# The streamed packed-weight stage with tiles normalised ahead, and the up bank's rescaling behind the third group on ScalarE instead of VectorE

### Which function is being tuned?

```
def _L0_ffn_ref(x, gate_up_packed, gate_up_scales, down_packed, down_scales):
    w_gu = _dequant_fp4(gate_up_packed, gate_up_scales, GROUP_SIZE)      # one scale per 128 inputs
    w_down = _dequant_fp4(down_packed, down_scales, GROUP_SIZE)
    gate_up = jnp.einsum('bsh,oh->bso', x, w_gu)
    gate, up = (gate_up[..., :I], gate_up[..., I:])                       # I = 1408
    h = jax.nn.silu(gate) * up
    y = jnp.einsum('bsi,hi->bsh', h, w_down)
    rms = jnp.sqrt(jnp.mean(y * y, axis=-1, keepdims=True) + EPS)
    return y / rms
def _quant_weight(w):                                                     # three matrices of the last layer
    scale = jnp.mean(jnp.abs(w)) + EPS
    wq = jnp.clip(jnp.round(w / scale), -1.0, 1.0)
    return (wq, scale)
def _fp8_quant_dequant(x):                                                # the context of the layer before it
    scale = FP8_E4M3_MAX / jnp.maximum(jnp.max(jnp.abs(x)), EPS)
    ...
x = x + jnp.tanh(g_xattn[0]) * _L0_xattn_ref(_layernorm(x), ...)          # stage 1
x = x + jnp.tanh(g_ffn[0]) * _L0_ffn_ref(_layernorm(x), ...)              # stage 2: the change
x = x + jnp.tanh(g_xattn[1]) * _L1_xattn_ref(_layernorm(x), ctx_2048, ...)# stages 3 and 4
x = x + jnp.tanh(g_ffn[1]) * _L1_ffn_ref(_layernorm(x), ...)
```

### Which lines change?

The next block's tiles 0 and 1 are normalised before the first update, into two buffers, tiles 2 and 3 one update earlier than before. The matrices come in pieces through a ring of five slots, each piece loaded twice: once for the sums (four inside the block, four in the turnover) and once to be rounded. Casting and clamping change places: ScalarE makes whole numbers in bfloat16, VectorE clamps them into `tern`. Half the context is quantised in the second and third turnovers, half in the last block's tail; its last subtraction is GpSimd's alone. The root operations for the next layer's statistics are done once per block (`deviations`), and the largest deviation comes from a centred copy that GpSimd makes. ScalarE rescales the up bank behind the third step.

```diff
-IN_HIDDEN = 3
+SLOTS2 = 5
+EARLY_SUMS = 4
+SUM_AFTER = (1, 3, 5, 7)
+LARGEST_IN_HIDDEN = ((0, 1, 2, 3), (), (), ())
+LARGEST_BEFORE = ((4, 5), (), (), ())
+LARGEST_AFTER = ((6, 7), (), (), ())
+QUANTISED = (((), ()), ((0,), (1,)), ((2,), (3,)), ((4, 5), (6, 7)))
...
# GpSimd
         def rms(n):
...
-            pool_rsqrt(core, pool, x2_step, n, out_mean_var[:, 1:2], x2_ve, x2_guess, x2_work, core.x2_rs[:, n:n + 1])
+        def centre(n):
+            pool.tensor_scalar(centred[:], core.resid[:, n, :], core.x2_mean_var[:, n, 0:1], None, ALU.subtract)
...
+        def deviations(b):
+            pool_rsqrt(core, pool, x2_step, b, core.x2_mean_var[:, tiles, 1], ..., core.x2_rs[:, tiles], BT)
...
-                if not last and f == F2 - 2:
-                    low(b, 0)
+            if not last:
+                low(b, 0)
+                low(b, 1)
+            for p in QUANTISED[b][0]:
+                context(p)
             for t in range(BT - 1):
                 rms(BT * b + t)
+                centre(BT * b + t)
+                if not last and t < 2:
+                    low(b, t + 2)
...
# ScalarE
+            act.activation(junk[:], piece, ACT.Abs, accum_out=part_abs[:, p:p + 1]).then_inc(abs_done, 1)
...
-                if k == 0:
-                    scale_up(b, f)
+                    scale_up(b, f, k)          # k in (0, 2)
...
+                if not last and k == KT - 1 and f in SUM_AFTER:
+                    sum_part(b, SUM_AFTER.index(f))
-                for part in range(BT):
-                    sum_part(b, part)
...
+            high(b, 0)
+            high(b, 1)
+            sum_part(b, 4)
+            sum_part(b, 5)
+            square(BT * b)
+            evacuate(b, 0)
+            sum_part(b, 6)
+            sum_part(b, 7)
+            high(b, 2)
+            for p in range(3):
+                keep_signs(b, p)
+            square(BT * b + 1)
+            evacuate(b, 1)
+            high(b, 3)
+            for p in range(3, 6):
+                keep_signs(b, p)
+            square(BT * b + 2)
+            evacuate(b, 2)
+            for p in range(6, PIECES):
+                keep_signs(b, p)
+            evacuate(b, 3)
...
# TensorE
-                down(b, 1, 0, 4)
+                down(b, 1, 0, 6)
                 pe.wait_ge(all_abs_done, b + 1)
                 pe.matmul(ps_limit[:, 0:1], core.ones[:], all_abs, start=True, stop=True).then_inc(limit_mm, 1)
-                down(b, 1, 4, F2)
+                down(b, 1, 6, F2)
...
# VectorE
-                    if k == 2:
-                        scale_up_late(b, f)
...
-                if last and f >= F2 - IN_HIDDEN:
-                    context(f - (F2 - IN_HIDDEN))
             if last:
+                for p in QUANTISED[b][0]:
+                    context(b, p)
                 for t in range(BT):
                     mean_square(BT * b + t)
                     finish(BT * b + t)
-                    for p in range(IN_HIDDEN, PIECES)[2 * t:2 * t + 2]:
-                        context(p)
+                    for p in QUANTISED[b][1][t:t + 1]:
+                        context(b, p)
+                    reach(BT * b + t)
                 continue
-            all_parts(b, ALU.add, BT * (b + 1), BT)
+            normalise(b, 0)
+            normalise(b, 1)
+            for p in LARGEST_BEFORE[b]:
+                largest_part(p)
+            for p in QUANTISED[b][0]:
+                context(b, p)
             mean_square(BT * b)
             finish(BT * b)
-            normalise(b, 1)
+            normalise(b, 2)
+            all_sums(b)
             threshold(b)
-            for p in range(3):
-                ternary(b, p)
+            round_piece(b, 0)
+            reach(BT * b)
+            round_piece(b, 1)
+            clamp(b, 0)
...
```

More of the change, by code:

```diff
@@ L50 @@
 CH = I4 // D
-MAXIMA_READY = 6
-PREPARED = 12
+MAXIMA_READY = 3
+PREPARED = 9
 XS = 2.0 ** 11
@@ L208, in stage1 @@
     var_done = sem("var_done")
[L209 to L212, removed]
+    guess_step = sem("guess_step")
+    newton_step = sem("newton_step")
     rs_done = sem("rs_done")
@@ L680, in newton_rsqrt, with pool_rsqrt @@
         dve.scalar_tensor_tensor(out, work, gate, guess, ALU.mult, ALU.mult).then_inc(done, 1)
-def pool_rsqrt(core, pool, steps, count, var, ve, guess, work, out):
-    small, minus_half, three_halves = (core.const[:, i:i + 1] for i in range(3))
+def pool_rsqrt(core, pool, steps, count, var, ve, guess, work, out, width=1):
+    small, minus_half, three_halves = (core.const[:, i:i + 1].broadcast_to([P, width]) for i in range(3))
     for i, (result, left, right, op) in enumerate((
@@ L724, in stage2 @@
     first_xl = [hl[:, t, :] for t in range(BT)]
-    sumsq, ms, rms_guess, rms_work, coef, all_abs, x2_ve, x2_guess, x2_work = (
-        single[:, i:i + 1] for i in range(9))
+    sumsq, ms, rms_guess, rms_work, coef, all_abs = (single[:, i:i + 1] for i in range(6))
     out_stats = sb("s2_out_stats", [P, 6], F32)
-    out_mean_var = single[:, 10:12]
+    x2_ve, x2_guess, x2_work = (sb(f"s2_x2_{name}", [P, BT], F32) for name in ("ve", "guess", "work"))
+    centred = sb("s2_centred", [P, D], F32)
+    junk = sb("s2_junk", [P, PIECE], BF16)
+    whole = sb("s2_whole", [P, 2, PIECE], BF16)
+    last_slot = sb("s2_last_slot", [P, PIECE], F32)
     part_abs = sb("s2_part_abs", [P, PIECES], F32)
+    part_max = sb("s2_part_max", [P, PIECES], F32)
+    lane_max = sb("s2_lane_max", [P, 1], F32)
     diag = sb("s2_diag", [P, P], F32)
@@ L733, in stage2 @@
     scaled, magic = rounded[:, 0, :], rounded[:, 1, :]
+    slots = [core.stage[:, MAT // 2 + i * PIECE:MAT // 2 + (i + 1) * PIECE] for i in range(SLOTS2 - 1)] + [last_slot[:]]
     ps_gu = scope.enter_context(nc.psum_tensor("s2_ps_gu", [P, BANKS, 2, BLOCK], F32))
@@ L759, in stage2, with landed @@
     for b, f, k in PARTS:
-        by_act += {0: [("gate", b, f, 0), ("up", b, f, 0)], 2: [("gate", b, f, 2)]}.get(k, [])
-        by_dve += {1: [("both", b, f, 1)], 2: [("up", b, f, 2)]}.get(k, [])
+        by_act += [("gate", b, f, k), ("up", b, f, k)] if k in (0, 2) else []
+        by_dve += [("both", b, f, 1)] if k == 1 else []
     act_scalings, dve_scalings = ({step: i + 1 for i, step in enumerate(steps)} for steps in (by_act, by_dve))
+    LOADS = []
+    for b in range(BLOCKS):
+        if b < BLOCKS - 1:
+            LOADS += [("sum", b, p) for p in range(EARLY_SUMS)]
+        LOADS += [("largest", CONTEXT, p) for p in LARGEST_IN_HIDDEN[b]]
+        LOADS += [("quantise", CONTEXT, p) for p in QUANTISED[b][0]]
+        if b < BLOCKS - 1:
+            LOADS += [("sum", b, p) for p in range(EARLY_SUMS, PIECES)]
+        LOADS += [("largest", CONTEXT, p) for p in LARGEST_BEFORE[b]]
+        if b < BLOCKS - 1:
+            LOADS += [("round", b, p) for p in range(PIECES)]
+        LOADS += [("largest", CONTEXT, p) for p in LARGEST_AFTER[b]]
+        LOADS += [("quantise", CONTEXT, p) for p in QUANTISED[b][1]]
+    load_at = {load: i for i, load in enumerate(LOADS)}
+    by_sum = {load: i + 1 for i, load in enumerate(of for of in LOADS if of[0] == "sum")}
+    by_vector = {load: i + 1 for i, load in enumerate(of for of in LOADS if of[0] != "sum")}
+    def landed(engine, load):
+        i = load_at[load]
+        engine.wait_ge(staged_in[i % SLOTS2], 16 * (i // SLOTS2 + 1))
+        return slots[i % SLOTS2]
     x_in = sem("x_in")
@@ L766, in stage2 @@
     rows_in = [None] + [sem(f"rows_in{b}") for b in range(1, BLOCKS)]
-    staged_in = [sem(f"staged_in{f}") for f in range(BT)]
+    staged_in = [sem(f"staged_in{i}") for i in range(SLOTS2)]
     g_mm, u_mm = sem("g_mm"), sem("u_mm")
@@ L805, in stage2, with quantised @@
     limit_done = sem("limit_done")
-    rounding = sem("rounding")
     piece_left = sem("piece_left")
-    rounded_done = sem("rounded_done")
+    whole_done = sem("whole_done")
     piece_done = sem("piece_done")
     quant = sem("quant")
-    half_quantised = sem("half_quantised")
+    piece_quantised = sem("piece_quantised")
     x2_step = sem("x2_step")
     block = scope.enter_context(nc.Block())
-    def quantised(p, half):
-        return core.stage[:, 0:MAT // 2].bitcast(BF16)[:, p * PIECE + half * PIECE // 2:p * PIECE + (half + 1) * PIECE // 2]
+    def quantised(p):
+        return core.stage[:, 0:MAT // 2].bitcast(BF16)[:, p * PIECE:(p + 1) * PIECE]
     @block.sync
@@ L821, in _ @@
         sp.wait_ge(first_rows[BT - 1], 16)
[L822 to L829, removed]
+        for i, (kind, matrix, p) in enumerate(LOADS):
+            if i >= SLOTS2:
+                before = LOADS[i - SLOTS2]
+                if before[0] == "sum":
+                    sp.wait_ge(abs_done, by_sum[before])
+                else:
+                    sp.wait_ge(piece_left, by_vector[before])
+            sp.dma_start(slots[i % SLOTS2], staged[matrix, :, p * PIECE:(p + 1) * PIECE]).then_inc(staged_in[i % SLOTS2], 16)
     @block.gpsimd
@@ L887, in _ @@
                 rms(BT * b - 1)
```

(132 more changed lines are left out.)

189 lines of the change are left out of this document (87 added, 102 removed).

### Where does the old version spend its time?

How to read it: one execution, slowest core, us unless ns; L and a number is a source line. 1 busy time by engine, 2 the same in 40 slices (tenths; PEclk the granted TensorE clock), 3 DMA queues, 4 the chain that set the end, 5 groups by cost and what they waited for, 6 DMA issues and landing times. The chain is left out here.

```text
span 827.4 us, 11636 instructions
## 1 busy us (share of the span) xinstructions
PE 657.4 (79%) x3397; PEld 306.8 (37%) x3443; DVE 624.0 (75%) x1149; ACT 480.1 (58%) x684; POOL 421.9 (51%) x586
## 2 busy tenths in 40 slices
PE   1699999469975899658986678970689999999997
PEld 0245555124432344223432233430234444444443
DVE  7788888158747484748847598877589999999974
ACT  5488877226664477445665446100367878787874
POOL 4346674344535254433544335565347676767741
PEclk9899999869998899979998899896899999999999
DMA  6467962199023000230004100000100000000001
GB/s 240 124 169 224 282 170 75 54 262 194 1 62 111 31 1 1 79 125 0 1 1 152 52 0 1 0 1 0 51 1 15 27 13 25 13 25 13 26 14 39
DMA packets 19048, 55.29 MB, mean 67 GB/s; under 512 B 2488, under 2 KB 3512, under 8 KB 18360
## 3 DMA queue, kind: packets, MB, share of 16 engines
q1 hardware_dynamic: 13528, 39.49, 15.3%
q0 software_dynamic: 5472, 15.21, 6.9%
HBM read 45.51 MB, written 9.18 MB: 66 GB/s over the span
## 5 line engine op out<-in xcount | busy, mean ns | idle before, releaser
L1015 PE MATMUL s_ps_gu<-s_xt,gu 128*128 128x512 f16 x352 | 139.1, 395 | 20.4 <-DVE s_ps_gu L1148 10.8
L1016 PE MATMUL s_ps_gu<-s_xt,gu 128*128 128x512 f16 x352 | 138.6, 394 | 0.0
L921 ACT ACTIVATE s_ps_gu<-s_ps_gu,gu_ratio 128x512 f32<-128x512 f32 x88 | 58.2, 661 | 44.9 <-PE s_ps_gu L1016 44.9
L1144 DVE TENSOR_TENSOR s_ps_gu<-s_ps_gu,gu_ratio 128x1024 f32<-128x1024 f32 x44 | 54.1, 1230 | 34.9 <-PE s_ps_gu L1016 33.9
L1058 PE MATMUL s_ps_gu<-down_hi,s_hh 128*128 128x512 bf16 x168 | 69.5, 414 | 6.1 <-DVE resid L1234 5.7
L1059 PE MATMUL s_ps_gu<-down_lo,s_hh 128*128 128x512 bf16 x173 | 72.0, 416 | 1.1 <-issue 0.9
L1060 PE MATMUL s_ps_gu<-down_hi,s_hl 128*128 128x512 bf16 x172 | 70.6, 411 | 0.2
L1646 PE MATMUL s_ps_g<-tern,s_xqt 128*128 128x512 fp8e4 x256 | 65.7, 379 | 1.1 <-ACT s_xqt L1562 0.9
L1646 PE MATMUL s_ps_u<-tern,s_xqt 128*128 128x512 fp8e4 x256 | 65.7, 379 | 0.0
L857 POOL CAST s_hh<-s_h 128x512 bf16<-128x512 f32 x44 | 30.0, 681 | 70.0 <-DVE s_h L1157 70.0
L1015 PEld LDWEIGHTS s_ps_gu<-s_xt,gu 128*128 128x128 bf16 x352 | 35.2, 100 | 78.5 <-DVE s_ps_gu L1148 15.4
(11 more groups left out here) (280 smaller groups left out, 1704.1 us busy)
## 6 DMA issues: line engine op xcount, KB each, us to landing
stage<-staged SPq DMA_DIRECT2D x32, 512.0 KB, 4.6
tern<-packed SPq DMA_DIRECT2D x11, 512.0 KB
stage<-ctx_t SPq DMA_DIRECT2D x4, 1024.0 KB, 9.9
out<-resid SPq DMA_DIRECT2D x16, 256.0 KB, 2.0
resid<-x SPq DMA_DIRECT2D x3, 1024.0 KB, 12.3
resid<-rows_after_experts POOLq DMA_DIRECT2D x3, 1024.0 KB, 12.9
tern<-packed SPq DMA_DIRECT2D x8, 352.0 KB
chunk_scale<-scales SPq DMA_DIRECT2D x8, 176.0 KB
```

What stands on the lines that cost most here:

```text
L921: act.activation(ps_g[:, f % BANKS, :], ps_g[:, f % BANKS, :], ACT.Copy, scale=core.gu_ratio[:, f, k:k + 1])\
L1015: pe.matmul(bank, core.gu[:, cols], x_hi, start=(k == 0), stop=False, skip_group_check=True)
L1016: return pe.matmul(bank, core.gu[:, cols], x_lo, start=False, stop=True, skip_group_check=True)
L1144: dve.tensor_tensor(ps_gu[:, f % BANKS], ps_gu[:, f % BANKS], ratio, ALU.mult).then_inc(scaled_by_dve, 1)
```

### How fast was the old version?

| | |
|---|---|
| time, median of 3 runs | 830.98 us (830.03 to 831.91) |
| the profiled execution: its time, its span | 829.15 us, 827.4 us |
| busy in the span: PE, DVE, ACT, POOL | 657.4, 624.0, 480.1, 421.9 us |
| PE busy in 290 to 310 us (groups) and in 250 to 270 us (turnover) | 20.00 and 9.43 us |
| granted TensorE clock in these two stretches | 1.00 and 0.82 |

### What did the forecast say?

It took TensorE's turnover waits behind a serial chain, and context pieces between the last block's updates, as the bounds, with ScalarE nearly full after: 831 - 22 (turnovers) - 11 (tail) - 3 (block waits) + 8 (sums) = 803 us, range 787 to 818.

### Faster or slower?

Faster: a run takes 4.2% less time than it did.

The changed kernel takes 796.46 us (median; 795.83 to 796.98), the kernel before 831.32 us in the same comparison: a ratio of 0.958 (95% interval 0.957 to 0.960). The forecast was 803 us, 787 to 818.

What follows compares the result with a forecast made beforehand.

Steps and rivals of the forecast that it cites:

- the two places of the gain: Stage 2's turnovers, net gain about 22 us, and the last block: tail 11 us less, waits inside the block 3 us.
- "A few us" from the waits inside the last block: Last block: a few us gained from waits that the context pieces caused inside it, 3 us in the sum.
- The tail, 11 us less: Last block's tail: one context piece between updates, only twice, not two; a root-guess step of 10.5 us, not 15.1.
- Turnovers 22 us less by normalising ahead: Three turnovers: two tiles normalised before the update, sums spread, root operations lifted out; net gain about 22 us.
- the step that named the cause: Turnovers: a serial chain of sums, square, update and normalised tile, plus GpSimd's root operations, delays the low halves.
- The three waits for low halves: TensorE's waits per turnover for the next tiles, 14.7 us together, about 44 us in three turnovers; should nearly vanish.
- the new waits: Turnovers: the threshold's matmul and the last copy, behind ScalarE's rounding, give 3 to 8 us back per turnover.
- Sums overflow a nearly full ScalarE, 8 us: Gate and up products: a fifth ScalarE pass nearly fills it; twelve sums of about 1.2 us overflow, some 8 us lost.
- The way to slower: ScalarE bounds gate and up products: 44 groups each 0.65 us later, sums cost whole, 838 us; slower 0.06.

### Why was the prediction right, and where it was not?

The forecast was 803 us, 787 to 818; it took 796.5 us against 831.3. The direction, the two places of the gain and the range hold. That the sum came so near is in part luck: the turnovers and the tail gained 8.4 us less than forecast, the last block's gate and up phase 9.6 us more, and the first three gate and up phases grew by 4.3 us less. Point by point:

- **The main cause.** The context's maxima and its quantisation left the last block, and the turnovers were shortened. The last block fell from 115.3 to 95.6 us, 19.7 of the 32.2 us by which the two profiled executions differ. With maxima and pieces put back there alone, it took 114.9 us again, each turnover fell from 40.9 to 37.4 us, and the kernel took 806.0 us: net, their new place is worth 9.6 us. The larger part, some 25 us, stayed with the context put back: it is the turnovers', which without any context work are 37.4 us where the kernel before had 46.7 us, less 3.5 us by which the first three gate and up phases are longer.
- **"A few us" from the waits inside the last block, 3 in the sum: the term most mis-sized.** That phase fell from 60.3 to 47.7 us, 12.6 us. The forecast had only the context's waits in mind and did not add up VectorE's load: 51.3 of 60.3 us busy with rescaling, maxima and pieces. TensorE waited 10.5 us in that phase before and 0.6 us after; the longest wait, for VectorE's up pass behind a context piece (TensorE, 465 to 530 us, kernel before):

```profile
517.15 0.61 PE L1015 MATMUL s_ps_gu<-s_xt,gu 128*128 128x512 f16 x1 [4.06 <-DVE s_ps_gu L1148]
```

It is a sum, not a single piece: with the up pass alone back on VectorE the phase took 47.9 us, with the pieces 49.5, with pieces and maxima 52.8, with all three 60.3 us. The loads add up group by group. From Silu to Silu, a group with maxima took 4.5 to 5.4 us before, the next four 3.45 us, and the one behind the first piece 11.0 us.
- **The tail, 11 us less.** 7.1 us less. From one root guess to the next, with one context piece between, the forecast put 10.5 us; it was 9.5 us (the kernel before had one such step too, of 9.62 us). But two whole pieces, each with GpSimd's subtraction of 2.34 us, stand ahead of the first update, which comes 15 us after the start of VectorE's last pass of the groups, where it was 8.5 us before.
- **Turnovers 22 us less by normalising ahead.** 17.5 us less, and the step that named the cause failed. The three waits for low halves did vanish, 14.7 us to none; but the new waits were 12.0 to 13.2 us, not 3 to 8. And the order of the normalisation was not what paid: with tiles 1 to 3 normalised late again the kernel took 793.1 us, 3.4 us less than the change. By the turnovers' length, normalising ahead and lifting GpSimd's seven root operations out of them replace each other: the three took 122.7 us with both, 122.0 ahead without lifting, 126.3 lifted but late, 135.4 with neither. Only normalising ahead removes the waits for the low halves: in three turnovers they were 44.2 us before, none with both, 2.3 ahead without lifting, 24.1 lifted but late, 27.7 with neither. Of the 17.5 us saved, 10.5 us are idle time of TensorE and 7.0 us its busy time (91.4 to 84.4 us for the same work): 56 of its down matmuls took over 0.55 us before, 29 after; at the higher clock one takes 0.38 us.
- **What else shortened the turnovers.** The four sums moved into the block: with all eight in the turnover the kernel took 801.4 us, and the second and third turnovers grew by 2.5 and 3.2 us (the first, by 7.6 us, also waits 11.1 us for a load). With late tiles and the root operations back in the turnovers the three took 135.4 us, still 4.7 us less than before, though they had taken in context work worth 10.4 us. What the sums do not explain of that lies in the new order of rounding, casting and clamping, which was not taken apart.
- **Sums overflow a nearly full ScalarE, 8 us.** The forecast let a fifth pass of ScalarE, the up bank's, fill it, so that the twelve sums overflow. A sum costs about 0.68 us inside a block, 8 us for twelve; with all of them in the turnovers, the three phases fell by 7.1 us. The size was right. That the fifth pass is what fills ScalarE was not: with it on VectorE, two groups with a sum still took 0.67 us more than two without, and the kernel took 798.8 us, 2.3 us more.
- **The way to slower**, ScalarE as the bound of every group, did not come: a group without a sum takes 3.53 us, 3.46 before.

The last wait of a turnover is in part ScalarE's order. With its last copy moved ahead of the last casts the next block starts 6 to 7 us earlier, but 4.4 us come back as a wait behind those casts, and the kernel took 789.8 us, 6.6 us less. What is left points to the chain of updating, rounding and casting on VectorE and ScalarE; no run shortened it.

In the last block the granted clock took part of the gain. After the 7.3 us wait before the last block the first 14 matmuls of 512 columns start 0.43 us apart, 1.2 GHz, then 0.216 us, 2.4 GHz; the phase's mean is 0.94. The kernel with tiles 1 to 3 normalised late, whose wait lies in front of the last transposes, has 1.00 there and 2.9 us less in that phase. The Trainium skill (TensorE: Matmul & The Clock Gate, Part 1) gives these two levels, with 426.7 and 215.7 ns between starts at 512 columns; the rows agree.

### What carries over to other kernels?

Add up an engine's load, group by group, before pricing one of its operations: VectorE's load in one phase fell from 51.3 to 26.1 us and the phase by 12.6 us, yet two of the three parts, put back one at a time, returned 0.2 and 1.8 us there. Look behind the stage too: the second of them, the context's pieces, cost 14.2 us more in the tail that follows. When a wait on the critical engine goes, look for the next one behind it, here 12 us where 14.7 us stood, and run each half of a paired remedy alone: here either half alone gave most of what both gave. If a wait must stay, it can cost less in front of a few short operations than right before a long dense phase.

### What did the runs show of the hardware?

VectorE's operations on the context can lengthen beside GpSimd's. VectorE's timeline, 501 to 513 us, of the change:

```profile
503.46 1.53 DVE L1296 TENSOR_SCALAR s_rounded<-s_rounded 128x1024 f32<-128x1024 f32 x1
...
510.38 0.69 DVE L1296 TENSOR_SCALAR s_rounded<-s_rounded 128x1024 f32<-128x1024 f32 x1
```

GpSimd, 501 to 509 us, the same run:

```profile
502.96 1.48 POOL L894 TENSOR_TENSOR s_hl<-s_h,s_hh 128x512 f16<-128x512 f32 x1
```

The same operation took 1.53 us while a GpSimd subtraction ran (502.96 to 504.44 us) and 0.69 us with GpSimd idle. The Trainium skill (SBUF — State Buffer, SBUF: two separate sides) says that the two share a pair of ports, and that a GpSimd instruction and a VectorE one that needs the shared pair (in a two-port mode, or with two inputs in SBUF) hold it whole, so that the later one blocks. The rows agree nearly: from the subtraction's end, 504.44, to VectorE's, 504.99, are 0.55 us of the 0.69 us that it takes alone, so most of its work lay behind the other's end. No row names the mode in which this VectorE operation ran. Two other rows of the same kernel (VectorE, 517 to 520 us, then GpSimd, 516 to 521 us) agree less:

```profile
518.47 1.06 DVE L1294 TENSOR_SCALAR s_rounded<-s_rounded 128x1024 int32<-128x1024 int32 x1
```

```profile
517.78 2.21 POOL L904 TENSOR_SCALAR s_centred<-resid,x_mean_var 128x512 f32<-128x512 f32 x1 [2.53 <-DVE x_mean_var L1318]
```

Here VectorE's operation, 0.69 us alone, took 1.06 us but ended at 519.53 us, 0.46 us before the GpSimd operation beside it. So it did not wait for the whole of that one; why, no run shows.
